# First cross attention of a 12-layer Perceiver kernel: four batches in one flow of 32 units, with the last two batches' keys and values made between the units

**Profile.** How to read it: one execution, slowest core, us unless ns; L and a number is a source line. 1 busy time by engine, 2 the same in 40 slices (tenths; PEclk the granted TensorE clock), 3 DMA queues, 4 the chain that set the end, 5 groups by cost and what they waited for, 6 DMA issues and landing times. The chain is left out here.

```text
span 4334.2 us, 67288 instructions
## 1 busy us (share of the span) xinstructions
PE 3467.7 (80%) x24908; PEld 2512.9 (58%) x24996; DVE 2742.0 (63%) x6737; ACT 2159.7 (50%) x4170; POOL 1095.0 (25%) x689
## 2 busy tenths in 40 slices
PE   3777897899577798789857779879976777987996
PEld 2445565677344565677634546567754464666774
DVE  2887653476688664357678866435767866633675
ACT  2883652343477464244457646324436855632442
POOL 0553530000244453000035355100004525510000
PEclk9998998899699899799979889989988988998997
DMA  6451012010354002000144300300015510020001
GB/s 213 69 69 41 18 49 70 8 31 21 46 70 85 12 20 96 21 16 24 33 61 56 73 20 12 116 1 23 16 33 73 73 43 20 20 108 1 24 16 34
DMA packets 108118, 198.67 MB, mean 46 GB/s; under 512 B 9442, under 2 KB 84108, under 8 KB 105868
## 3 DMA queue, kind: packets, MB, share of 16 engines
q1 hardware_dynamic: 107788, 194.25, 20.2%
HBM read 141.23 MB, written 0.52 MB: 33 GB/s over the span
## 5 line engine op out<-in xcount | busy, mean ns | idle before, releaser
L211 POOL TENSOR_TENSOR stat<-stat,weights 128x2 f32<-128x2 f32 (+1 forms) x52 | 35.1, 675 | 2157.8 <-DVE stat L201 2061.6
L735 DVE TENSOR_SCALAR_CACHE_REDUCE arena<-scores_banks 128x1024 f32<-128x1024 f32 (+1 forms) x512 | 486.5, 988 | 46.0 <-PE scores_banks L546 45.4
L703 POOL TENSOR_TENSOR arena<-arena 128x1601 f32<-128x1601 f32 x120 | 431.8, 3598 | 327.8 <-DVE arena L748 327.8
L646 ACT ACTIVATE arena<-arena,small 128x1601 f32<-128x1601 f32 x256 | 418.9, 1636 | 140.8 <-DVE small L738 137.7
L1941 POOL TENSOR_TENSOR row_numbers<-row_numbers,weights 128x8 f32<-128x8 f32 (+1 forms) x224 | 378.6, 1691 | 367.1 <-DVE row_numbers L1989 364.8
L298 PE MATMUL bank_d<-arena,ctx_rows 128*128 128x128 f32 (+3 forms) x3536 | 423.0, 277 | 2.1 <-DVE weights L2405 2.1
L298 PEld LDWEIGHTS bank_d<-arena,ctx_rows 128*128 128x128 f32 (+1 forms) x3536 | 405.3, 192 | 2.9 <-DVE weights L2405 2.9
L546 PE MATMUL scores_banks<-arena,weights 128*128 128x512 bf16 (+1 forms) x936 | 243.7, 346 | 123.5 <-DVE arena L735 79.7
L1988 DVE TENSOR_REDUCE row_numbers<-weights 128x8 f32<-128x512 f32 (+1 forms) x224 | 152.9, 683 | 201.2 <-ACT weights L1869 137.9
L314 ACT ACTIVATE arena<-arena,small 128x1601 f32<-128x1601 f32 x136 | 222.5, 1636 | 85.3 <-DVE small L349 85.0
L1798 PE MATMUL bank_d<-arena,weights 128*128 128x128 f32 (+2 forms) x1792 | 225.5, 280 | 13.8 <-DVE small L2039 6.7
(11 more groups left out here) (481 smaller groups left out, 8143.5 us busy)
## 6 DMA issues: line engine op xcount, KB each, us to landing
arena<-weights SPq DMA_DIRECT2D x256, 150.1 KB, 4.5
weights<-in_weights SPq DMA_DIRECT2D x8, 4096.0 KB, 12.9
ctx_cols<-in_ctxT SPq DMA_DIRECT2D x34, 800.5 KB, 7.3
ctx_rows<-in_ctx SPq DMA_DIRECT2D x34, 768.0 KB
arena<-weights SPq DMA_DIRECT2D x128, 100.1 KB, 4.6
arena<-in_experts SPq DMA_DIRECT2D x4, 3072.0 KB, 10.0
weights<-in_weights SPq DMA_DIRECT2D x1, 11791.0 KB, 42.9
arena<-in_ctxT SPq DMA_DIRECT2D x8, 800.5 KB
```

What stands on the lines that cost most here:

```text
L646: act.activation(buf(u, s), buf(u, s), ACT.Exp, bias=negmax_col(u, s), accum_out=first_total(u) if s == 0 else second_total(u)).then_inc(p ...
L703: pool.tensor_tensor(buf(u, 0), buf(u, 0), buf(u, 1), ALU.add).then_inc(weights.sem, 1)
L735: dve.tensor_scalar(buf(u, s)[:, a:e], M.psS[:, a:e], 1.0, None, ALU.mult, ALU.max, accum_out=max_col(u, s, p)).then_inc(used.sem, 1)
```

**Old kernel.**

| what | value |
|---|---|
| time, median of 3 | 4341.28 us |
| the profiled execution: own time, span | 4335.8 us, 4334.2 us |
| mean granted TensorE clock | 0.903 |
| busy share of the span: PE, DVE, ACT, POOL | 80%, 63%, 50%, 25% |
| in 260 to 270 us (units of the second call), busy of 10 us: PE, DVE, ACT, POOL | 7.88, 9.71, 9.21, 6.10 us |
| the addition on GpSimd (L703), x120: mean | 3598 ns |
| maximum of 1024 and of 577 columns on VectorE (L735), mean of both | 988 ns |
| exponential of 1601 columns on ScalarE (L646), mean | 1636 ns |
| one key stack copy, 150.1 KB or 100.1 KB: issue to landing, median | 4.5 us, 4.6 us |
| forming of the shares (L755 to L760) in flow: start to the next maximum | 275.11 to 277.04 us |
| first maximum of the unit with the fold to the next unit's | 283.12 to 289.81 us |

**Reference program.**

```python
x = x + _L0_xattn_ref(layernorm(x), ctx, ctx, ...)
q = query @ qw.T + qb;  k = key @ kw.T + kb;  v = value @ vw.T + vb     # 64 / 1601 / 1601 rows, 128 wide
q1, q2 = q[..., :4], q[..., 4:];  k1, k2 = k[..., :4], k[..., 4:]        # of each head
a1 = softmax(q1 @ k1.T * SCALING);  a2 = softmax(q2 @ k2.T * SCALING)
out = ((a1 - lam * a2) @ v) * (1 - 0.2)
x  += out @ out_proj_weight.T + out_proj_bias
```

**Patch.** Layer 0 is called once in a pass, for four batches: 32 units in one flow. The prologue makes the queries of both pairs and the keys and values of the first two batches. The keys and values of the third and fourth batch are made beside units 9 to 24, in slices: TensorE makes a slice after the turn of a unit, in one of the three banks that the turns go through; ScalarE moves it between its moves and the second exponential; VectorE forms the rest of the high part after a unit's second maximum; the middle part follows the second exponential on ScalarE. The low part of these two batches is made in one operation on GpSimd, after the additions of units 13 and 21. Three of the four batches now have their shares and their fold within the flow. The parts of keys, the values and the shares live in two buffers each, used in turn. The column loads are issued after units 3, 4, 18 and 26.

```diff
+C0_BESIDE = {9: [("k", 2, 0)], 10: [("k", 2, 1)], 12: [("k", 2, 2)], 13: [("k", 2, 3)],
+             14: [("v", 2, 0)], 15: [("v", 2, 1), ("v", 2, 2)], 16: [("v", 2, 3)],
+             17: [("k", 3, 0)], 18: [("k", 3, 1)], 20: [("k", 3, 2)], 21: [("k", 3, 3)],
+             22: [("v", 3, 0)], 23: [("v", 3, 1), ("v", 3, 2)], 24: [("v", 3, 3)]}
+def bank_order(units):
+    order = [("v", b, c) for b in range(2) for c in range(3)]
+    for u in range(units + 3):
+        if 2 <= u < units + 2:
+            order.extend(("u", u - 2, c) for c in range(4))
+        if u in (11, 19, 27):
+            order.append(("s", (u - 11) // 8))
+        order.extend(C0_BESIDE[u] if u in C0_BESIDE else [])
+    return {what: i for i, what in enumerate(order)}
...
-def cross0(nc, M, k, places, load_cols):
-    NU = 16
+def cross0(nc, M, places, load_cols):
+    NU = 32
...
@@ sync
+                        elif part == 1:
+                            sp.wait_ge(moved.sem, moved.at(place_of["k", b, 3] + 1))
+                        else:
+                            sp.wait_ge(k_lo.sem, k_lo.at(4 * (b + 1) if b < 2 else b + 7))
...
-                if u in (8, 10):
+                if u in (3, 4):
...
+                if u in (18, 26):
...
@@ tensor
+            def project_beside(what, b, c):
+                at = place_of[what, b, c]
+                pe.wait_ge(moved.sem, moved.at(at - 2))
+                if (what, c) == ("k", 0):
+                    pe.wait_ge(M.cols[b - 2].sem, cols_in[b - 2] + 16)
+                if what == "k":
+                    a, e = sides[c]
+                    mm = pe.matmul(keys_bank(b, c), M.w("x0_wk"), M.ctxT[b - 2][:, a:e], start=True, stop=True)
+                else:
+                    for j in chunks[c]:
+                        a, m = CTX_TILES[j]
+                        mm = pe.matmul(banks[at % 3][0:m, (j % 4) * P:(j % 4 + 1) * P], M.ctxT[b - 2][:, a:a + m], M.w("x0_wv"),
+                                       start=True, stop=True)
+                mm.then_inc(turned.sem, 1)
...
                 if 2 <= u < NU + 2:
                     turn(u - 2)
+                if u in (11, 19, 27):
...
+                for what, b, c in C0_BESIDE[u] if u in C0_BESIDE else []:
+                    project_beside(what, b, c)
...
@@ scalar
+                beside = C0_BESIDE[u] if u in C0_BESIDE else []
+                for what, b, c in beside:
+                    if what == "k":
+                        high(b, c)
+                    else:
+                        move_beside(b, c)
                 if u < NU:
                     exponential(u, 1)
+                for what, b, c in beside:
+                    if what == "k":
+                        middle(b, c)
...
@@ gpsimd
                 add_second(u)
+                if u in (13, 21):
+                    b = u // 8 + 1
+                    pool.wait_ge(moved.sem, moved.at(place_of["k", b, 3] + 1))
+                    pool.tensor_tensor(kp[b % 2][2][:, :], left[b % 2][:, 0:S], kp[b % 2][1][:, :],
+                                       ALU.subtract).then_inc(k_lo.sem, 1)
...
@@ vector
+                for what, b, c in C0_BESIDE[u] if u in C0_BESIDE else []:
+                    if what == "k":
+                        rest_of_high(b, c)
+                if u in (9, 17, 25):
+                    form_spread((u - 9) // 8)
+                if u in (13, 21, 29):
...
-            cross0_of(0), cross0_of(1),
+            lambda i: cross0(nc, M, A["places"], lambda sp, k, b: reload_cols(sp, i, k, b)),
...
-UPTO = 13
+UPTO = 12
```

More of the change, by code:

```diff
@@ L379 @@
 C0_QSTACK = C0_PARTS + 16 * P
[L380 to L383, removed]
+C0_Q = C0_QSTACK + 8 * P
+C0_ATT = C0_Q + 4 * P
+C0_SPREAD = C0_ATT + 2 * P
 C0_SHARE = C0_SPREAD + 2 * P
@@ L386 @@
 C0_KPART, C0_LEFT = 0, 6 * HALF_S
-C0_V, C0_PLACES, C0_UNITQ = 0, 2 * NT * P, 2 * NT * P + 3 * P
-assert C0_LEFT + 2 * 1604 <= AWAY
+C0_V, C0_PLACES, C0_UNITQ = 0, 2 * 13 * P, 2 * 13 * P + 3 * P
+C0_QPART = C0_UNITQ + 32 * P
+assert C0_LEFT + 2 * 1604 <= AWAY and C0_QPART + 3 * P <= AWAY
+C0_BESIDE = {9: [("k", 2, 0)], 10: [("k", 2, 1)], 12: [("k", 2, 2)], 13: [("k", 2, 3)],
[3 rows of a table added]
+def bank_order(units):
[7 more added lines that the diff above has]
+    return {what: i for i, what in enumerate(order)}
 def project_out(nc, M, ks, terms):
@@ L431, in cross0 @@
     cols_in = [c.at(0) for c in M.cols]
+    place_of = bank_order(NU)
     V = [M.away(1, C0_V + NT * P * b, NT * P) for b in range(2)]
@@ L437, in cross0 @@
     P16 = M.at(C0_PARTS, 16 * P).rearrange("p (u h t) -> p u h t", u=16, h=2)
[L438 to L441, removed]
+    q, rest = M.at(C0_Q, 2 * P), M.at(C0_Q + 2 * P, 2 * P)
+    qp = [M.away(1, C0_QPART + i * P, P).bitcast(BF16) for i in range(3)]
+    q_stack = [M.at(C0_QSTACK + 4 * P * k, 4 * P).bitcast(BF16) for k in BOTH]
+    att = M.at(C0_ATT, 2 * P)
     L = [M.at(C0_SPREAD + P * b, P) for b in range(2)]
@@ L445, in cross0 @@
     chunks = [list(range(4 * c, 4 * c + 4)) for c in range(3)] + [[12]]
-    sums_slot = 6 + 4 * 10
     sums = M.at(C0_SHARE, P)
-    norm = LayerNorm(M, (k,))
+    norm = LayerNorm(M, BOTH)
     def buf(u, s):
@@ L475, in slot @@
     def slot(u, c):
-        return 6 + 4 * u + c + (u >= 10)
+        return place_of["u", u, c]
     def keys_bank(b, n):
         a, e = sides[n]
+        if b >= 2:
+            return banks[place_of["k", b, n] % 3][:, 0:e - a]
         if b == 0:
@@ L493, in stack_keys @@
                 first = [0, 48, 96, 128]
-                rows = kp[u // 8][part][16 * (u % 8):16 * (u % 8 + 1), :]
+                rows = kp[(u // 8) % 2][part][16 * (u % 8):16 * (u % 8 + 1), :]
                 sp.dma_start(stack(u)[first[part]:first[part + 1], :],
@@ L499, in _ @@
             for u in range(NU):
-                for part, ready in enumerate((k_hi, k_mid, k_lo)):
+                b = u // 8
+                for part in range(3):
                     if u % 8 == 0:
-                        sp.wait_ge(ready.sem, ready.at(4 * (u // 8 + 1)))
+                        if part == 0:
+                            sp.wait_ge(k_hi.sem, k_hi.at(4 * (b + 1)))
+                        elif part == 1 and b < 2:
+                            sp.wait_ge(k_mid.sem, k_mid.at(4 * (b + 1)))
+                        elif part == 1:
+                            sp.wait_ge(moved.sem, moved.at(place_of["k", b, 3] + 1))
+                        else:
+                            sp.wait_ge(k_lo.sem, k_lo.at(4 * (b + 1) if b < 2 else b + 7))
                     if u >= 3 and part == 0:
@@ L505, in _ @@
                     stack_keys(u, part)
-                if u in (8, 10):
-                    b = (u - 8) // 2
-                    sp.wait_ge(v_tail.sem, v_tail.at(2 * b + 1))
-                    load_cols(sp, b)
+                if u in (3, 4):
+                    sp.wait_ge(v_tail.sem, v_tail.at(2 * (u - 3) + 1))
+                    load_cols(sp, 1, u - 3)
+                if u in (18, 26):
+                    b = u // 8
+                    sp.wait_ge(turned.sem, turned.at(place_of["v", b, 3] + 1))
+                    load_cols(sp, 0, b - 2)
         @block.tensor
@@ L539, in score @@
                     pe.wait_ge(formed.sem, formed.at(u + 1))
+                    if u == 0:
+                        pe.wait_ge(q_moved.sem, q_moved.at(2))
                     pe.wait_ge(stacked[u % 3].sem, stacked[u % 3].at(48 * (u // 3 + 1)))
@@ L582, in fold @@
                         mm = pe.matmul(dst[32 * g:32 * (g + 1), :], M.w("fold32")[:, 32 * i:32 * (i + 1)],
-                                       P16[:, 8 * b + 2 * g + i // 2, i % 2, :], start=(i == 0), stop=(i == 3))
+                                       P16[:, 8 * (b % 2) + 2 * g + i // 2, i % 2, :], start=(i == 0), stop=(i == 3))
                 return mm
@@ L587, in spread_shares @@
                 pe.wait_ge(spread.sem, spread.at(2 * (b + 1)))
-                return pe.matmul(dst, L[b], M.w("same_token"), start=True, stop=True)
+                return pe.matmul(dst, L[b % 2], M.w("same_token"), start=True, stop=True)
             project_keys(0)
             norm.on_tensor(pe)
-            pe.matmul(M.psD[:, 0:P], M.w("x0_wq"), M.XNT(k), start=True, stop=True).then_inc(q_done.sem, 1)
+            pe.matmul(M.psD[:, 0:2 * P], M.w("x0_wq"), M.xnT[:, :], start=True, stop=True).then_inc(q_done.sem, 1)
             project_keys(1)
@@ L601, in _ @@
                         r = slice(32 * g, 32 * (g + 1))
-                        mm = pe.matmul(M.psS[:, 512 * g + P * a:512 * g + P * (a + 1)], place[r, a, i, :], qp[i][r, :], start=(i == 0),
+                        mm = pe.matmul(M.psS[:, 512 * g + 2 * P * a:512 * g + 2 * P * (a + 1)], place[r, a, i, :], qp[i][r, :], start=(i == 0),
                                        stop=(i == 2))
@@ L615, in _ @@
                     turn(u - 2)
[L616 to L621, removed]
+                if u in (11, 19, 27):
+                    b = (u - 11) // 8
```

(87 more changed lines are left out.)

10 lines of the change are left out of this document (3 added, 7 removed).

**Effect.** New time over old: 0.9966, so close to no change.

The kernel after takes 4323.0 us (median of 6, 4321.35 to 4324.52), the kernel before 4340.42 us (median of 6). The medians lie 17.4 us apart, 4.4 us for each of the four loop passes on average. The ratio is 0.9966, with a 95% interval of 0.9956 to 0.9976: 0.34% faster, some 15 us. The profiled executions differ by 14.2 us of span (4334.2 and 4320.0 us).

The account below looks back on a forecast made before the run. VectorE was taken to set the pace, each of its waits adding to the end. A pass gains 27.4 us and loses 28.4 us, +4 us over four passes; leaning slightly below that gave 4338 us, range 4308 to 4366.

Parts of the forecast that it names:

- the seam: Between layer 0's two calls, once per pass: 33.6 us shrink to 7.7 us in one flow, a gain of 25.9 us.
- the ramp behind it: Behind the place where the second call began: the ramp goes too, a gain of about 1.5 us a pass.
- The value slices: TensorE makes value chunks ahead of the scores, 1.06 us each: three and the tail cost 3.6 us a batch, 7.2 for two.
- The key slices: Key chain TensorE, ScalarE, VectorE: a 512-column slice holds VectorE 1.85 us, the 65-column one 0.9 us; 12.9 us for two batches.
- The third batch's shares and fold within the flow: One more batch has its shares and fold inside the flow, adding 3.5 us a pass.
- The low rows on GpSimd: Made after unit 13's addition, then copied (4.6 us to landing): units 16 and 24 wait about 1.5 us each.
- GpSimd's lag: GpSimd running behind in the flow, charged at 1 us more a pass.
- Prologue and end: Charged for the wider queries: 0.8 us more a pass.
- The written sum: Whole kernel: a pass gains 27.4 us and loses 28.4 us, +4 us over four passes.
- the single figure: Whole kernel: 4338 us, set slightly below the sum because the stall estimates stack every wait as if none overlapped.
- The lead for "faster": Whole kernel: faster by over 0.2% chance 0.43, within 0.2% 0.29, slower 0.28.
- its route to 4300 us: Keys' chain hides behind VectorE's shares, or slices cost only VectorE's own 0.74 us: some 10 us a pass less, 4300 us.

**Why the prediction came out within its range, and which steps missed.**

A unit's length is the time from its first maximum on VectorE to the next unit's, and the units are numbered through, 0 to 31 in a pass. Figures of a unit are of the third pass.

**What made the kernel faster.** One thing: the seam between the two calls of layer 0 in each pass is gone. It had cost 27.0 us: unit 15 to unit 16 took 28.02 us where a plain unit takes 5.64 us (22.4 us), and the ramp behind it another 4.6 us. Against that stand 22.2 us more in the units and 1.45 us more in prologue and end. 27.0 less 23.7 leaves 3.3 us; the first three units, 1.0 us shorter in the third pass, and a last plain unit 0.2 us longer bring it to some 4 us, against 3.9 us by which layer 0 is shorter in that pass. Over the four passes layer 0 is 13.0 us shorter, as the fourth gains only 1.6 us there; the layer behind gives 2.8 us back in that pass, and the profiled executions differ by 14.2 us in all. With the keys and values of the last two batches left out, the kernel took 4280.3 us against 4323.0 us, and its first layer 57 us less. The gain was not lost off the critical path; it was paid back in the units, where VectorE has no slack.

**What bounds the units.** The prediction said that VectorE sets the pace and that every wait of it there counts. That holds for the pace: a plain unit is 5.64 us in both kernels, and each slice lengthens its own unit. That every wait adds to the end does not hold, as the low rows below show.

**The seam.** Predicted 25.9 us and 1.5 us of ramp, 27.4 us in all; measured 25.9 us (22.4 us at unit 15 and 3.6 us at unit 16) and 1.0 us in units 17 and 18, 27.0 us in all. The ramp behind the seam goes with the clock. In three passes of the kernel before unit 16 took 9.2 us and in the fourth 7.57 us, and the granted clock differed. Windows over unit 16 of the kernel before, third and fourth pass:

```profile
2343.90:2353.10 9.20, 8.03 (x52) 6.90 (x51) 6.08 (x14) 5.06 (x8) 3.40 (x6) 0.81 0.80 97
3408.70:3416.20 7.50, 6.33 (x52) 5.20 (x51) 6.04 (x14) 5.05 (x8) 3.36 (x6) 1.00 0.91 121
```

The same 52 instructions keep TensorE busy for 8.03 us at a granted clock of 0.81 and for 6.33 us at 1.00, and VectorE's work stays at 6.1 us. From the first to the last maximum the fourth pass of the kernel before is 2.5 us shorter than the third, all of it in units 16 to 18, so there was less to gain.

**The value slices.** Predicted 3.6 us a batch; units 14, 15 and 16 are longer by 1.28, 2.09 and 0.47 us, 3.8 us. TensorE makes the slice ahead of the next scores, and VectorE waits for those.

**The key slices: the step that failed first.** The prediction took 1.85 us for each full slice and 0.9 us for the short one, added to whatever the unit held before, 6.45 us a batch. Alone in its unit a full slice costs more, 2.03 us (1.31 us of waiting for the high part, 0.75 us of work). But beside other small work it costs less: unit 9 grew by 1.00 us, unit 10 by 1.62 us, unit 13 by 0.25 us. The sum is 4.9 us a batch; taken for both batches, that is 3.1 us a pass less than forecast. The reason, shown for units 9 and 17, is a wait that the prediction did not see: the forming of the shares and the attended rows already stood still beside GpSimd's addition. In the kernel before, forming takes 1.96 us of unit 9, of which 0.85 us is work. Behind a key slice GpSimd is through, and its two last operations fall from 1.46 to 0.41 us. Behind the short slice of unit 13 the product of the attended rows took 1.25 us in place of 1.77 us. With these operations placed where GpSimd is idle, nothing else changed, the kernel took 4295.9 us in place of 4323.0 us, and unit 9 took 7.67 us, a plain unit and one full slice. Unit 10 stands at 7.7 us as well: the 0.4 us by which it had been longer than a plain unit before are gone behind the slice; what they were was not looked into.

**The third batch's shares and fold within the flow.** Predicted 3.5 us; measured 5.0 us (1.96, 1.05 and 1.95 us in units 25, 27 and 29). With the forming at its 1.93 us and the fold at 6.69 less 5.64 us, both in the table of the kernel before, only 0.5 us of the 3.5 us is left for the attended rows, as if they were only worked. Their product of 64 columns took 1.77 us beside GpSimd's addition and 0.22 us behind it, so most of it was waiting for GpSimd.

**The low rows on GpSimd: a cost that did not come.** The prediction charged 3.0 us a pass for units 16 and 24 waiting for a late copy of the low rows, and 1 us for GpSimd's lag. Nothing of it shows in the units' lengths. The operation ended at 2319.0 us, some 3.4 us before the scores of unit 16 began (2322.42 us). Its copy landed 2.7 us after its issue, where the prediction had 4.6 us, and 0.7 us ahead of the scores; they followed the two value slices of unit 15. So the wait for the copy was not absent but hidden: unit 15 is 2.09 us longer for its value slices, and without them the copy would have held the scores up by an estimated 1.4 us (2.09 less 0.7 us). Charging both was the mistake. The operation does hold up VectorE's scaling in unit 15 (1.85 in place of 1.05 us), but VectorE waits for scores later in that unit anyway: 1.22 us, and 2.03 us when the low rows are made elsewhere, with the unit at 7.7 us either way. Made on VectorE they cost 2.0 us a batch, and the kernel took 4349.97 us, 0.25% more than the kernel before; layer 0 took 988.1 us in the four passes, against 981.9 us before the change and 968.9 us after it. So this small part decides on which side of the old time layer 0 ends; behind layer 0 that kernel takes 8.5 us more than the changed one.

**Prologue and end.** Predicted 0.8 us; measured 1.1 and 0.35 us: moving the queries of both pairs takes ScalarE 1.94 in place of 1.02 us ahead of unit 0.

**The sum.** 28.4 us were to be lost a pass; 23.7 us were, in the third pass. The misses of 3.1 us (keys) and 4.0 us (low rows) went one way, those of 1.5 us (shares), 0.5 us (values) and 0.65 us (prologue and end) the other; together they are 4.5 us of the 4.7 us. The written sum said 4 us slower and the single figure 3 us faster, and the kernel became 15 to 17 us faster. The range of 4308 to 4366 us holds the measured 4323 us, but it is over three times as wide as the gain and holds the old time as well, so that the time fell into it says little for the sum. The lead for "faster" (0.43 against 0.29 for no change) rested on waits overlapping. That is what happened: in the key slices beside the shares, which it had named as part of its route to 4300 us, and in the copy of the low rows behind the value slices, which it had not. The route as a whole, 1.1 us less for each of six slices and half of the values' wait, did not come: in units 10, 12, 18 and 20 the chain is bare, and the values cost their full wait.

**Two engines at one port.** VectorE's product of 64 columns took 1.77 us beside GpSimd's addition and 0.22 us behind it, and GpSimd's queries took 2.21 in place of 0.62 us behind VectorE's long subtraction; all of these read two tensors in SBUF. The Trainium skill, in "SBUF — State Buffer", section "SBUF: two separate sides", says that VectorE and GpSimd share a pair of SBUF ports as an exclusive lock: whoever starts first keeps it for the whole instruction, and the other waits. This concerns a VectorE instruction in a two-port mode or with two inputs in SBUF, the latter against a GpSimd instruction that reads SBUF. The traces agree, with these figures.

**What to carry to other kernels.**

Joining two flows gains the seam once and pays for all that moves between the units; where the busiest engine has no slack, count each moved slice as the wait for its chain plus its work (here 1.31 and 0.75 us for a full key slice). Before adding terms, look at what the unit already waits for: a new wait placed ahead of an old one can absorb it, and of two waits for the same scores only the later one counts. VectorE's small operations from SBUF to SBUF that stand still beside a GpSimd instruction belong where GpSimd is idle: moving them was worth 27 us here, more than the whole change.

**What the runs showed that was not expected.**

- Some of VectorE's small operations on SBUF end only with GpSimd's running addition: a pair of 64 x 64 elements took 1.47 in place of 0.41 us, a product of 128 x 64 took 1.77 in place of 0.22 us. Not all do: the clearing of 128 x 128 elements and the reciprocal of 128 x 8 ran beside the same addition in 0.17 and 0.20 us, and so did the maxima, which read PSUM and write SBUF, in their usual 1.22 us. If GpSimd starts another instruction at once, the second of the pair waits for that one too (1.81 us for the pair, and a unit of 7.96 in place of 7.60 us).
- The self-attention layer behind the changed one took 28.4 us in the kernel after and 31.2 us in the kernel with the low rows on VectorE, with a granted clock of 0.80 against 0.50 in the same stretch. The busy times of VectorE and ScalarE over the layer are the same within 0.1 us, so the clock is the only difference found; no run changes it alone. One layer can thus give or take 2.8 us a pass without any change in it. In the profiled kernel before one pass of four was at 31.2 us. What decides between the two was not tried.
- The profiled executions differ by 14.2 us and the medians by 17.4 us. The 3.2 us between are not explained; they are within the spread of the runs (the kernel before ran from 4335.08 to 4343.02 us).
